# A landmark softmax in a convolution phase: maximum subtracted and rows summed on VectorE, one exponential of 256 columns on ScalarE

## The chip, the cores and the metric

One Trainium2 chip, all 8 of its cores. Each core runs the same program. The time is the device time of the slowest core, in microseconds (us). A core has five engines that run their own instruction streams in order and meet at semaphores: TensorE (PE; its weight loads are shown as PEld), VectorE (DVE), ScalarE (ACT), GpSimd (POOL) and SyncE (SP, which here only issues DMAs).

## The reference, cut to what matters

Two layers, each added to its input after a group normalisation `_gn`. The first is a convolution whose 3x3 taps depend on the image. The second is an attention with 64 landmarks ("Nystrom" attention). The change lies in the softmax of the landmark scores, `attn2`:

```python
x = x + _L0_conv_ref(_gn(x), ...)          # 32 images of 128 x 48 x 48
x = x + _L1_conv_ref(_gn(x), ...)

# in _L1_conv_ref: b = 32 images, h = 8 heads, d = 16, m = 64 landmarks, n = 2304, l = n // m
q_land = q.reshape(b, h, m, l, d).mean(axis=3)
k_land = k.reshape(b, h, m, l, d).mean(axis=3)
sim2 = jnp.einsum('bhid,bhjd->bhij', q_land, k_land)
attn2 = jax.nn.softmax(sim2, axis=-1)
attn2_inv = moore_penrose_pinv(attn2)      # starts from z = attn2.T / (max column sum * max row sum), over all images
out = attn1 @ attn2_inv @ (attn3 @ v)
```

`moore_penrose_pinv` divides by a maximum over all images and heads. So every core needs `attn2` of all 32 images before its inverse can begin, and every core computes the whole first layer. Each core then does the inverse and the attention for 4 images of its own.

## The kernel before

There are three phases: `phase_conv` (to about 370 us), then `phase_pinv`, then `phase_attention`. The change is in `phase_conv`.

`phase_conv` walks over the 32 images in turns. Each engine has a function `one(t)` that is called for t = -3 to 34 and does, in a fixed order written out by hand, the pieces of several images that are due in turn t. Image t+3 is loaded and read for the first time, t+2 gets its statistics and its tap weights, t+1 is convolved, t gets its output and residual, t-2 its landmarks (`landmarks`, `landmarks_out`), and t-3 its landmark scores and their softmax. So the softmax of image 0 falls in turn 3 and that of image 31 in turn 34. From turn 30 on there is no image left for the tap weights (`tap_factors`, `tap_weights`, `dynamic_weights`), and the turns get shorter. Nothing reorders the instructions: the order in each `one(t)` and the semaphores decide everything.

What the following parts name, by line of the kernel before:

- DVE, in the order of a turn: `residual` 0 and 1 (L303), `statistics` (L309 to L314), a first third of `maxima` (L322), `scale` (L330 to L340; it waits for POOL's `rstd`, L245; from turn 30 on it begins with L338 instead of L330), `score_max` (L366), `residual` 2 and 3 (L303), `landmark_sums` (L356), `tap_factors` (L346 to L351), `softmax_factor` (L371), the rest of `maxima`. In every fourth turn from turn 7 on there is also `column_max` between residual 0 and 1.
- ACT: `image_mean`, `x1_mean_`, three `f_out` (L454), `x1_square` (L439), `softmax_exp` (L480), `y_out` (L462), `image_square` (L428), `y_out`, `dynamic_weights` (L467; it waits for PE's `tap_weights`, L583, which waits for DVE's `tap_factors`), `landmarks_out` (L472, the tile `qk`).
- POOL: `spread_keys` (L254, for the next scores; it waits for L472; for the last four images QL and KL at L251 and L252 come first), `x1_half_1` (L234), `rstd` (L245), `x1_half_2` (L240; it is behind a wait for DVE's `scale`), `image_half` (L227), `normalise` (L260; it waits for DVE's `softmax_factor`), and in turns 0 to 7 a memset of 128x512 behind it. The next turn's `spread_keys` follows.
- PE: `scores` writes the 256 score columns of an image (4 pairs of heads by 64) into PSUM, `pL[:, 256:512]`. `landmarks` (L592) writes columns 64 to 192 of the same bank, and waits for the semaphore `l_exp` of the softmax before.

The softmax of one image before the change has these steps. DVE reduces each group of 64 score columns to its negated maximum `nmx`, 128x4 (L366). ACT runs four exponentials of 64 columns, each with one column of `nmx` as its bias, and each with an accumulated sum written to `SM` (L480; the trace shows four ACTIVATE and four accumulator reads). DVE takes the reciprocal `RC` of the four sums (L371). POOL multiplies (L260).

Of the kernel before, what the change touches and what calls it, by code (L numbers as in the profile page):

```python
# [7 lines left out]
ALU = mybir.AluOpType  # L8
ACT = mybir.ActivationFunctionType
AX = mybir.AxisListType  # L10
# [10 lines left out]
LM = 64  # L21
SEG = N // LM
PAIRS = NH // 2
# [52 lines left out]
def build(nc, x, tables, weights, skew, consts, out):  # L76

    with ExitStack() as whole:
# [27 lines left out]
        XD, BD = ([sb(whole, f"{n}{j}", [128, PAIRS, 2 * LM]) for j in range(SLOTS)] for n in ("XD", "BD"))  # L106

        phase_conv(nc, locals())


# [12 lines left out]
def phase_conv(nc, g):  # L123
# [5 lines left out]
    wq, wk, X1, XALL, QL, KL, R2, NM2, SM, RC, RM = (  # L129
        g[n] for n in ("wq", "wk", "X1", "XALL", "QL", "KL", "R2", "NM2", "SM", "RC", "RM"))  # L130
    gmat = K[:, K_G:K_G + 128]
    with ExitStack() as ph:
        t_ = lambda name, shape, dt=F32: sb(ph, "c_" + name, shape, dt)
# [25 lines left out]
        sum1, sum2 = t_("sum1", [C, LM, SEG // 2]), t_("sum2", [C, LM, SEG // 4])  # L159
        lsum, xl = t_("lsum", [C, 2, LM]), t_("xl", [C, LM])  # L160
        qk, kbd = t_("qk", [128, 2, LM]), t_("kbd", [128, NH, LM])
        nmx, ex = t_("nmx", [128, PAIRS]), t_("ex", [128, PAIRS, LM])

        x_loaded = [s(f"x_loaded{r}") for r in range(XRING)]
        k_loaded, t_loaded, w_loaded, zeroed, bias_ps, bias_ready = (s(n) for n in ("k_loaded", "t_loaded", "w_loaded", "zeroed", "bias_ps", "bias_ready"))
# [5 lines left out]
        l_xl, l_land, l_qk, l_kbd, l_sim, l_max, l_exp, l_rc, l_xs, col_ready, col_max = (  # L171
            s("l_" + n) for n in ("xl", "land", "qk", "kbd", "sim", "max", "exp", "rc", "xs", "col_ready", "col_max"))
# [4 lines left out]
        pS, pL = PS[:, 6], PS[:, 7]  # L177
# [13 lines left out]
        def rounds(one):  # L191

            for t in range(-3, B + 3):
                one(t)
# [3 lines left out]
        @block.sync  # L198
        def _(sp):
            def load(b):  # L200
                if b >= XRING:
                    sp.wait_ge(resid, OGR * (b - XRING + 1))
                sp.dma_start(X[:, b % XRING, :], x[b]).then_inc(x_loaded[b % XRING], 16)

            load(0)
            sp.dma_start(K[:], g["consts"]).then_inc(k_loaded, 16)
            sp.dma_start(T[:], g["tables"]).then_inc(t_loaded, 16)
            load(1)
            sp.dma_start(g["W"][:], g["weights"]).then_inc(w_loaded, 16)
            for b in range(2, B):  # L210
                load(b)
# [84 lines left out]
        def _(dve):  # L296
            v = nc.vector
# [65 lines left out]
            def score_max(l):  # L363

                dve.wait_ge(l_sim, l + 1)
                v.tensor_reduce(nmx[:], pL[:, 256:512].rearrange("p (a j) -> p a j", a=PAIRS), axis=AX.X, op=ALU.max, negate=True).then_inc(l_max, 1)  # L366

            def softmax_factor(y):

                dve.wait_ge(l_exp, y + 1)  # L370
                v.reciprocal(RC[:, y, :], SM[:, y, :]).then_inc(l_rc, 1)  # L371

            def column_max(j):
# [9 lines left out]
            def one(t):  # L383
# [13 lines left out]
                if here(t - 3):  # L397
                    score_max(t - 3)
# [9 lines left out]
                if here(t - 3):  # L408
                    softmax_factor(t - 3)
# [8 lines left out]
        @block.scalar  # L418
        def _(act):
            a = nc.scalar  # L420

            act.wait_ge(zeroed, 1)

            def image_square(u):

                act.wait_ge(x_loaded[u % XRING], 16 * (u // XRING + 1))
                src = X[:, u % XRING, :]
                a.activation(junk[:, u % 2], src, ACT.Square, scale=N ** -0.5, accum_out=st[:, u % 2, 2:3])  # L428

            def image_mean(u):  # L430

                act.wait_ge(x_half, u + 1)
                a.activation(junkm[:, u % 2], hx[:], ACT.Copy, scale=1.0 / N, accum_out=st[:, u % 2, 0:1]).then_inc(x_mean, 1)

            def x1_square(b):

                act.wait_ge(resid, OGR * (b + 1))
                src = X1[:, b % MINE, :]
                a.activation(junk1[:, b % 2], src, ACT.Square, scale=N ** -0.5, accum_out=st[:, b % 2, 3:4]).then_inc(x1_squared, 1)  # L439

            def x1_mean_(b):

                act.wait_ge(x1_sums, b + 1)
                a.activation(junkl[:, b % 2], lsum[:, b % 2, :], ACT.Copy, scale=1.0 / N, accum_out=st[:, b % 2, 1:2]).then_inc(x1_mean, 1)

            def f_out(m, c):

                act.wait_ge(f_ready, FCH * m + c + 1)
                if c == 0:
                    act.wait_ge(n_t, m + 1)  # L450
                    if m >= 1:
                        act.wait_ge(conv_ready, 2 * m)
                per = BLOCKS // FCH
                a.activation(FP[:, per * c:per * (c + 1), 1:WW + 1], PS[:, f_bank(c), F_COLS[c]].rearrange("p (i w) -> p i w", w=WW),  # L454
                             ACT.Relu, bias=fb[:, m % 2:m % 2 + 1]).then_inc(f_evac, 1)

            def y_out(m, half):

                act.wait_ge(conv_ready, 2 * m + half + 1)
                if m >= 2 and half == 0:  # L460
                    act.wait_ge(out_ready, 2 * (m - 1))
                a.copy(Y[:, m % 2, YCOLS * half:YCOLS * (half + 1)], PS[:, Y_BANK + half, Y_COLS]).then_inc(y_ready, 1)  # L462

            def dynamic_weights(n):

                act.wait_ge(n_wps, n + 1)
                a.activation(Wd[:, n % 2, :], pS[:, 256:256 + TAPCOLS], ACT.Relu).then_inc(n_w, 1)  # L467

            def landmarks_out(l):

                act.wait_ge(l_land, l + 1)
                a.copy(qk[:], pL[:, 64:64 + 2 * LM].rearrange("p (t j) -> p t j", t=2)).then_inc(l_qk, 1)  # L472

            def softmax_exp(y):

                act.wait_ge(l_max, y + 1)
                if y >= 1:
                    act.wait_ge(l_xs, y)
                for p in range(PAIRS):
                    last = a.activation(ex[:, p, :], pL[:, 256 + LM * p:256 + LM * (p + 1)], ACT.Exp, bias=nmx[:, p:p + 1],  # L480
                                        accum_out=SM[:, y, p:p + 1])
                last.then_inc(l_exp, 1)

            def one(t):

                if here(t + 2):
                    image_mean(t + 2)
                if here(t - 2):
                    x1_mean_(t - 2)
                if here(t + 1):  # L490
                    for c in range(FCH):
                        f_out(t + 1, c)
                if here(t - 1) and t < B:
                    x1_square(t - 1)
                if here(t - 3):
                    softmax_exp(t - 3)
                if here(t + 1):
                    y_out(t + 1, 0)
                if here(t + 3):
                    image_square(t + 3)  # L500
                if here(t + 1):
                    y_out(t + 1, 1)
                if here(t + 2):
                    dynamic_weights(t + 2)
                if here(t - 2):
                    landmarks_out(t - 2)
                if t == B - 1:
                    x1_square(t)

            rounds(one)  # L510

        @block.tensor
        def _(pe):
# [71 lines left out]
            def landmarks(l):  # L585

                pe.wait_ge(l_xl, l + 1)
                if l == 0:
                    pe.wait_ge(w_loaded, 16)
                if l >= 1:  # L590
                    pe.wait_ge(l_exp, l)
                mm(pL[:, 64:64 + LM], wq, xl[:], start=True, stop=True)  # L592
                mm(pL[:, 64 + LM:64 + 2 * LM], wk, xl[:], start=True, stop=True).then_inc(l_land, 1)

# [27 lines left out]
            def one(t):  # L622

                if here(t):
                    out_half(t, 0)
                if here(t + 1):
                    f_chunk(t + 1, 0)
                if here(t) and sums_due(t):
                    column_sums(t // 4 - 1)
                if here(t + 1):  # L630
                    f_chunk(t + 1, 1)
                if here(t + 2) or here(t - 2):
                    group_stats(t)
                if here(t + 1):
                    f_chunk(t + 1, 2)
                if here(t):
                    out_half(t, 1)
                if here(t - 3):
                    scores(t - 3)
                if here(t + 1):  # L640
                    conv_half(t + 1, 0)
                if here(t + 2):
                    select(t + 2)
                if here(t + 1):
                    conv_half(t + 1, 1)
                if here(t - 2):
                    landmarks(t - 2)
                if here(t + 2):
                    tap_weights(t + 2)
                if t == B + 2:  # L650
                    column_sums(B // 4 - 1)
# [977 lines left out]
```

## Time and profile before

| | |
|---|---|
| time, 3 runs | 841.41 us median (840.11 to 842.25) |
| the profiled execution | 840.3 us, its slowest core's span 838.5 us |
| the other cores' spans in it | 835.6 to 838.3 us |
| busy share of the span | PE 87%, DVE 74%, ACT 70%, POOL 46% |
| the phase with the change | from the start to about 370 us |

All cores do the same work in `phase_conv`, and their spans are within 0.4% of each other. The rows further down are from the slowest core. Two habits of the trace matter in reading them. The time behind a start is the duration of that instruction, and the next instruction of the same engine can start a little before it ends. And the number in square brackets is the time that the engine sat idle just before, with the instruction that ended the wait.

### The profile page before, as it was taken

The numbers are of one execution on the slowest core, as the hardware profiler recorded it, in microseconds if no ns is written. First come the engines' busy times: TensorE is split into PE (matmuls) and PEld (weight loads), VectorE is DVE, ScalarE is ACT, GpSimd is POOL, SyncE is SP. The second block draws the span as 40 slices with busy tenths as digits, with TensorE's granted clock in tenths as the row PEclk, the third lists the DMA queues.
The fourth block names the chain that finished last, engine by engine and source line by source line (L and its number), as shares of the span: only waits on it lengthen the run. The fifth ranks groups of instructions, "written<-read, shape, count | busy, mean of one in ns | idle before, by whom it ended". The sixth has DMA issues, their size and how long they took to land. (4 is left out here: it accounts for less than half of the span.)

```text
span 838.5 us, 16451 instructions; the slowest of 8 cores (835.6 to 838.5 us)
## 1 busy us (share of the span) xinstructions
PE 728.4 (87%) x6022; PEld 409.4 (49%) x6022; DVE 620.7 (74%) x1211; ACT 587.4 (70%) x1351; POOL 381.7 (46%) x323
## 2 busy tenths in 40 slices
PE   1998889898989898358977899999999999999996
PEld 0444444444444444238875554446544555446542
DVE  3798889888888887539997474775747584676856
ACT  3799999999999997427977567745667367654541
POOL 3488888888888887427722042002400033002300
PEclk9999999999999999559998999999999999999998
DMA  8333444444333320000002000001000100001001
GB/s 266 135 115 114 117 117 125 125 124 129 118 114 114 114 59 1 1 0 2 2 1 57 1 2 1 0 1 59 1 1 1 48 10 1 1 1 57 1 1 57
DMA packets 8191, 45.97 MB, mean 55 GB/s; under 512 B 688, under 2 KB 2992, under 8 KB 3632
## 3 DMA queue, kind: packets, MB, share of 16 engines
q1 hardware_dynamic: 8112, 44.92, 17.2%
q8 instruction: 49, 0.80, 0.4%
q14 instruction: 30, 0.25, 0.1%
HBM read 40.20 MB, written 4.72 MB: 54 GB/s over the span
## 5 line engine op out<-in xcount | busy, mean ns | idle before, releaser
L553 PE MATMUL PS<-c_FP,c_Wd 128*64 128x288 f32 x768 | 106.5, 411 | 0.7 <-ACT c_FP L454 0.7
L303 DVE SCALAR_TENSOR_TENSOR X<-PS,c_bias_o,c_X 128x576 f32<-128x576 f32 x128 | 98.3, 802 | 1.8 <-PE PS L522 1.8
L1128 DVE TENSOR_REDUCE pm<-PS 128x1 f32<-128x384 f32 x96 | 50.3, 553 | 59.9 <-PE PS L1472 59.6
L322 DVE TENSOR_REDUCE c_raw<-c_X 128x3 f32<-128x768 f32 x96 | 86.9, 929 | 0.2 <-issue 0.2
L227 POOL TENSOR_TENSOR c_hx<-c_X 128x1152 f32<-128x1152 f32 x32 | 84.2, 2633 | 3.8 <-DVE c_wcs L335 3.5
L540 PE MATMUL PS<-c_X,c_wcs 128*32 128x384 f32 (+1 forms) x768 | 78.3, 498 | 1.2 <-ACT c_FP L454 0.5
L1232 ACT ACTIVATE E<-PS 128x384 f32<-128x384 f32 x96 | 45.2, 493 | 43.3 <-PE PS L1404 43.2
L1119 DVE TENSOR_REDUCE M<-PS 128x8 f32<-128x512 f32 x72 | 49.4, 687 | 33.4 <-PE PS L1368 33.1
L1224 ACT ACTIVATE E<-PS 128x512 f32<-128x512 f32 x72 | 43.0, 597 | 43.3 <-PE PS L1344 42.8
L234 POOL TENSOR_TENSOR c_sum<-X 128x1152 f32<-128x1152 f32 x31 | 71.0, 2290 | 4.9 <-issue 4.6
L1098 POOL TENSOR_TENSOR E<-E 128x512 f32<-128x512 f32 x32 | 43.1, 1347 | 66.0 <-ACT E L1224 66.0
L428 ACT ACTIVATE c_junk<-c_X 128x2304 bf16<-128x2304 f32 x32 | 68.8, 2150 | 1.8 <-DMA c_X<-in_x 1.0
L1154 DVE RECIPROCAL rec<-PS 128x384 f32<-128x384 f32 x24 | 61.2, 2549 | 10.7 <-PE PS L1436 10.7
L553 PEld LDWEIGHTS PS<-c_FP,c_Wd 128*64 128x64 f32 x768 | 51.5, 135 | 34.6 <-ACT c_FP L454 3.3
L439 ACT ACTIVATE c_junk<-X 128x2304 bf16<-128x2304 f32 x32 | 67.7, 2116 | 0.0
L454 ACT ACTIVATE c_FP<-PS,c_fb 128x384 f32<-128x384 f32 x96 | 53.6, 605 | 17.4 <-PE PS L540 17.3
L522 PE MATMUL PS<-c_Y,c_T 32*128 32x288 f32 x512 | 56.0, 451 | 1.3 <-DVE X L303 1.3
L1054 POOL TENSOR_TENSOR KBDA<-KL,K 64x256 f32<-64x256 f32 x4 | 2.4, 607 | 118.4 <-PE PS L1404 118.2
L240 POOL TENSOR_TENSOR c_sum<-c_sum 128x576 f32<-128x576 f32 x31 | 40.5, 1307 | 33.4 <-DVE c_wcs L335 33.1
L480 ACT ACTIVATE c_ex<-PS,c_nmx 128x64 f32<-128x64 f32 x128 | 38.4, 313 | 22.8 <-DVE c_nmx L366 22.8
L1344 PE MATMUL PS<-QBDA,kTA 128*128 128x256 f32 x144 | 47.5, 412 | 1.3 <-ACT RES L1240 1.3
L1462 PE MATMUL PS<-XN,W 128*128 128x384 f32 x96 | 43.4, 534 | 5.7 <-ACT VP L1260 2.9
(199 smaller groups left out, 1742.5 us busy)
## 6 DMA issues: line engine op xcount, KB each, us to landing
c_X<-in_x SPq DMA_DIRECT2D x32, 1152.0 KB, 6.3
out<-X SPq DMA_DIRECT2D x3, 1152.0 KB, 4.2
out<-X SPq DMA_DIRECT2D x1, 768.0 KB, 3.3
c_T<-in_tables SPq DMA_DIRECT2D x1, 609.5 KB, 10.7
TM<-in_skew SPq DMA_DIRECT2D x1, 512.0 KB, 6.5
TNP<-in_skew SPq DMA_DIRECT2D x1, 512.0 KB, 7.4
out<-X SPq DMA_DIRECT2D x1, 384.0 KB, 2.3
K<-in_consts SPq DMA_DIRECT2D x1, 377.0 KB, 8.9
```

The lines of the kernel that those rows point to most:

```text
L227: p.tensor_tensor(hx[:], X[:, u % XRING, 0:N // 2], X[:, u % XRING, N // 2:N], ALU.add).then_inc(x_half, 1)
L234: p.tensor_tensor(sum1[:], seg[:, :, 0:SEG // 2], seg[:, :, SEG // 2:SEG], ALU.add)
L303: v.scalar_tensor_tensor(out_rows(X1[:, b % MINE, :], half, par), PS[:, O_BANK + par:O_BANK + par + 3:2, 0:YCOLS].rearrange("p h (i w) -> ...
L322: v.tensor_reduce(raw2[:, n % 2, KK * k:KK * (k + 1)], part, axis=AX.XY, op=ALU.max)
L428: a.activation(junk[:, u % 2], src, ACT.Square, scale=N ** -0.5, accum_out=st[:, u % 2, 2:3])
L439: a.activation(junk1[:, b % 2], src, ACT.Square, scale=N ** -0.5, accum_out=st[:, b % 2, 3:4]).then_inc(x1_squared, 1)
L454: a.activation(FP[:, per * c:per * (c + 1), 1:WW + 1], PS[:, f_bank(c), F_COLS[c]].rearrange("p (i w) -> p i w", w=WW), ACT.Relu, bias=fb[ ...
L522: last = mm(PS[:, O_BANK + q, 0:YCOLS], wfz[rows, q, :], Y[rows, b % 2, YCOLS * half:YCOLS * (half + 1)], start=True, stop=True)
L540: last = mm(dst[:, WW * (first - per * c):WW * (last_ - per * c)], wcs[:, m % 2, :], rows[:, r0:r0 + 2 * (last_ - first) - 1:2, :], start= ...
L553: last = mm(PS[64 * h:64 * (h + 1), Y_BANK + half, Y_COLS], Wd[:, m % 2, 64 * dx:64 * (dx + 1)], FP[:, i0:i0 + 2 * per - 1:2, dx:dx + WW], ...
L1128: v.tensor_reduce(pm3[:, p, c:c + 1], PS[:, AUX[bank], 0:CW], axis=AX.X, op=ALU.max).then_inc(aux_free[bank], 1)
L1154: v.reciprocal(rec[:], PS[:, den, 0:CW])
```

## The change

`score_max` gets a second instruction: behind a drain, DVE adds the negated maximum to the 256 score columns and writes the result to a new SBUF tile `shifted` (128x4x64). The semaphore `l_max` is now raised by this addition. `softmax_exp` becomes one ACTIVATE of 256 columns from `shifted` without bias and without accumulated sum. `softmax_factor` sums the 64 columns of each group on DVE (a reduction from `ex` into `SM`), drains, and then takes the reciprocal. PE's `landmarks` waits for `l_max` in place of `l_exp`. The drain is an instruction of its own that holds DVE until its earlier writes are done; the listings of order below don't show it.

```diff
-        nmx, ex = t_("nmx", [128, PAIRS]), t_("ex", [128, PAIRS, LM])
+        nmx, ex, shifted = t_("nmx", [128, PAIRS]), t_("ex", [128, PAIRS, LM]), t_("shifted", [128, PAIRS, LM])
...
             def score_max(l):
                 dve.wait_ge(l_sim, l + 1)
-                v.tensor_reduce(nmx[:], pL[:, 256:512].rearrange("p (a j) -> p a j", a=PAIRS), axis=AX.X, op=ALU.max, negate=True).then_inc(l_max, 1)
+                v.tensor_reduce(nmx[:], pL[:, 256:512].rearrange("p (a j) -> p a j", a=PAIRS), axis=AX.X, op=ALU.max, negate=True)
+                v.drain()
+                v.tensor_tensor(shifted[:], pL[:, 256:512].rearrange("p (a j) -> p a j", a=PAIRS),
+                                nmx[:].unsqueeze(2).to_broadcast([128, PAIRS, LM]), ALU.add).then_inc(l_max, 1)
             def softmax_factor(y):
                 dve.wait_ge(l_exp, y + 1)
+                v.tensor_reduce(SM[:, y, :], ex[:], axis=AX.X, op=ALU.add)
+                v.drain()
                 v.reciprocal(RC[:, y, :], SM[:, y, :]).then_inc(l_rc, 1)
...
-                for p in range(PAIRS):
-                    last = a.activation(ex[:, p, :], pL[:, 256 + LM * p:256 + LM * (p + 1)], ACT.Exp, bias=nmx[:, p:p + 1],
-                                        accum_out=SM[:, y, p:p + 1])
-                last.then_inc(l_exp, 1)
+                a.activation(ex[:], shifted[:], ACT.Exp).then_inc(l_exp, 1)
...
                 if l >= 1:
-                    pe.wait_ge(l_exp, l)
+                    pe.wait_ge(l_max, l)
```

Below the changed lines the line numbers of the new kernel are 5 higher on DVE and ACT's part, and 2 higher on PE's and after.

DVE in the middle of a turn, before, from the maximum to the reciprocal (`c_` marks the tiles of `phase_conv`; PS is PSUM; the brackets name the semaphores waited for):

```order
L340 TENSOR_SCALAR c_xl<-c_lsum,c_gseg,c_r 128x64
L366 TENSOR_REDUCE c_nmx<-PS 128x4 [waits l_sim]
L303 SCALAR_TENSOR_TENSOR X<-PS,c_bias_o,c_X 128x12x48 [waits out_ready] x2
L356 TENSOR_REDUCE c_lsum<-c_sum 128x64 [waits x1_half]
L346 TENSOR_TENSOR c_fb<-PS,c_T 128x1 [waits n_sel]
L347 TENSOR_TENSOR PS<-PS,c_T 18x128
L349 SCALAR_TENSOR_TENSOR PS<-PS,c_T 18x128
L351 TENSOR_TENSOR c_T<-PS,c_T 18x128
L371 RECIPROCAL RC<-SM 128x4 [waits l_exp]
```

And now:

```order
L340 TENSOR_SCALAR c_xl<-c_lsum,c_gseg,c_r 128x64
L366 TENSOR_REDUCE c_nmx<-PS 128x4 [waits l_sim]
L368 TENSOR_TENSOR c_shifted<-PS,c_nmx 128x256
L303 SCALAR_TENSOR_TENSOR X<-PS,c_bias_o,c_X 128x12x48 [waits out_ready] x2
L356 TENSOR_REDUCE c_lsum<-c_sum 128x64 [waits x1_half]
L346 TENSOR_TENSOR c_fb<-PS,c_T 128x1 [waits n_sel]
L347 TENSOR_TENSOR PS<-PS,c_T 18x128
L349 SCALAR_TENSOR_TENSOR PS<-PS,c_T 18x128
L351 TENSOR_TENSOR c_T<-PS,c_T 18x128
L374 TENSOR_REDUCE SM<-c_ex 128x4 [waits l_exp]
L376 RECIPROCAL RC<-SM 128x4
```

The addition L368 stands ahead of everything from the residuals to the tap factors, and the reduction L374 stands behind the tap factors and ahead of the reciprocal, where it takes over the wait for `l_exp`.

ACT around the exponentials of a turn, before:

```order
L439 ACTIVATE c_junk,c_st<-X 128x2304 [waits resid]
L480 ACTIVATE c_ex,SM<-PS,c_nmx 128x64 [waits l_xs,l_max]
L480 ACTIVATE c_ex,SM<-PS,c_nmx 128x64 x3
L462 COPY c_Y<-PS 128x288 [waits out_ready,conv_ready]
L428 ACTIVATE c_junk,c_st<-c_X 128x2304 [waits x_loaded3]
L462 COPY c_Y<-PS 128x288 [waits conv_ready]
L467 ACTIVATE c_Wd<-PS 128x192 [waits n_wps]
L472 COPY c_qk<-PS 128x128 [waits l_land]
```

And now:

```order
L444 ACTIVATE c_junk,c_st<-X 128x2304 [waits resid]
L484 ACTIVATE c_ex<-c_shifted 128x256 [waits l_xs,l_max]
L467 COPY c_Y<-PS 128x288 [waits out_ready,conv_ready]
L433 ACTIVATE c_junk,c_st<-c_X 128x2304 [waits x_loaded3]
L467 COPY c_Y<-PS 128x288 [waits conv_ready]
L472 ACTIVATE c_Wd<-PS 128x192 [waits n_wps]
L477 COPY c_qk<-PS 128x128 [waits l_land]
```

Four exponentials have become one, in the same place; all that stands around it has kept its order and its waits.

## Rows read from the trace of the kernel before

**Rows 1.** Busy time by engine (PE, PEld, DVE, ACT, POOL), clock, DMA, GB/s; turns 8 to 28.
```profile
111.00:323.00 212.00, 189.69 (x2104) 96.92 (x2100) 187.14 (x488) 197.38 (x484) 177.72 (x127) 1.00 0.36 108
```

**Rows 2.** Timeline of DVE, one turn: start us, duration us, what, idle before.
```profile
201.92 0.30 DVE L330 TENSOR_SCALAR c_XS<-c_raw,c_gm,c_r 128x18 f32<-128x18 f32 x1 [0.85 <-POOL c_r L245]
...
202.60 0.31 DVE L340 TENSOR_SCALAR c_xl<-c_lsum,c_gseg,c_r 128x64 f32<-128x64 f32 x1
202.82 0.41 DVE L366 TENSOR_REDUCE c_nmx<-PS 128x4 f32<-128x256 f32 x1
203.15 1.53 DVE L303 SCALAR_TENSOR_TENSOR X<-PS,c_bias_o,c_X 128x576 f32<-128x576 f32 x2
...
205.33 0.28 DVE L347 TENSOR_TENSOR PS<-PS,c_T 18x128 f32<-18x128 f32 x1
205.69 0.29 DVE L349 SCALAR_TENSOR_TENSOR PS<-PS,c_T 18x128 f32<-18x128 f32 x1
...
206.26 0.15 DVE L371 RECIPROCAL RC<-SM 128x4 f32<-128x4 f32 x1
...
212.00 0.30 DVE L330 TENSOR_SCALAR c_XS<-c_raw,c_gm,c_r 128x18 f32<-128x18 f32 x1 [0.85 <-POOL c_r L245]
```

**Rows 3.** Timeline of ACT, the same turn.
```profile
203.27 0.31 ACT L480 ACTIVATE c_ex<-PS,c_nmx 128x64 f32<-128x64 f32 x1 [0.18 <-DVE c_nmx L366]
...
204.44 0.41 ACT L462 COPY c_Y<-PS 128x288 f32<-128x288 f32 x1
...
207.11 0.37 ACT L467 ACTIVATE c_Wd<-PS 128x192 f32<-128x192 f32 x1
```

**Rows 4.** Timeline of all engines, from turn 29 into turn 30.
```profile
322.88 0.30 DVE L330 TENSOR_SCALAR c_XS<-c_raw,c_gm,c_r 128x18 f32<-128x18 f32 x1 [1.71 <-POOL c_r L245]
...
327.22 0.15 DVE L371 RECIPROCAL RC<-SM 128x4 f32<-128x4 f32 x1
...
327.55 0.61 POOL L260 TENSOR_TENSOR XALL<-c_ex,RC 128x256 f32<-128x256 f32 x1 [2.25 <-DVE RC L371]
...
327.97 0.33 ACT L467 ACTIVATE c_Wd<-PS 128x192 f32<-128x192 f32 x1 [1.50 <-PE PS L583]
...
328.63 1.04 POOL L254 TENSOR_TENSOR c_kbd<-c_qk,c_pmask 128x512 f32<-128x512 f32 x1 [0.47 <-ACT c_qk L472]
...
332.82 0.15 DVE L338 COPY R<-c_r 128x1 f32<-128x1 f32 x1 [2.12 <-POOL c_r L245]
```

**Rows 5.** Timeline of all engines, turns 30 and 31.
```profile
337.00 0.61 POOL L260 TENSOR_TENSOR XALL<-c_ex,RC 128x256 f32<-128x256 f32 x1 [2.76 <-DVE RC L371]
...
337.70 0.24 POOL L251 TENSOR_SCALAR QL<-c_qk 128x64 f32<-128x64 f32 x1
...
342.68 1.27 POOL L240 TENSOR_TENSOR c_sum<-c_sum 128x576 f32<-128x576 f32 x1 [0.16 <-issue]
342.75 1.26 DVE L340 TENSOR_SCALAR c_xl<-c_lsum,c_gseg,c_r 128x64 f32<-128x64 f32 x1
```

**Rows 6.** Timeline of all engines, turn 3, the first with a softmax.
```profile
60.24 0.30 DVE L330 TENSOR_SCALAR c_XS<-c_raw,c_gm,c_r 128x18 f32<-128x18 f32 x1 [0.85 <-POOL c_r L245]
...
65.19 0.61 POOL L260 TENSOR_TENSOR XALL<-c_ex,RC 128x256 f32<-128x256 f32 x1
...
66.23 1.04 POOL L254 TENSOR_TENSOR c_kbd<-c_qk,c_pmask 128x512 f32<-128x512 f32 x1
...
70.42 0.30 DVE L330 TENSOR_SCALAR c_XS<-c_raw,c_gm,c_r 128x18 f32<-128x18 f32 x1 [0.95 <-POOL c_r L245]
```

**Rows 7.** Timeline of all engines, turn 32.
```profile
353.01 0.42 DVE L366 TENSOR_REDUCE c_nmx<-PS 128x4 f32<-128x256 f32 x1
...
354.80 0.18 DVE L371 RECIPROCAL RC<-SM 128x4 f32<-128x4 f32 x1 [1.36 <-ACT c_ex L480]
...
354.91 0.66 PE L592 MATMUL PS<-c_xl,W 128*128 128x64 f32 x2 [1.94 <-ACT c_ex L480]
...
356.49 0.24 POOL L251 TENSOR_SCALAR QL<-c_qk 128x64 f32<-128x64 f32 x1 [0.73 <-ACT c_qk L472]
```

## The prediction, made before the changed kernel ran

> **What bounds the kernel now.** I read the view by stretches first, over the turns that repeat, 111 to 323 us [rows 1]. ACT is busy 197.4 of 212 us, PE 189.7, DVE 187.1, POOL 177.7, at full clock. Four engines between 84% and 93% mean that no engine alone sets the turn; a loop through several does. So next I followed one turn in the timeline. DVE's L330 starts at 201.92 and again at 212.00 [rows 2]: a turn is 10.08 us. DVE's only idle time in it is the 0.85 us before L330, where it waits for POOL's L245. ACT waits 0.18 us for the maximum L366 [rows 3], runs the four exponentials in 1.17 us (203.27 to 204.44), and comes to L467 at 207.11, 5.19 us after L330.
>
> To see which way through the loop is tight I looked for a turn in which ACT has less to do. Turn 29 is that turn, since no new image is squared there [rows 4]. ACT's L467 waits 1.50 us for PE's L583, which waits for the tap factors that DVE finishes just ahead of L371. From L330 (322.88) to L467 (327.97) it is 5.09 us by this way of DVE and PE. In the turn at 202 us ACT came only 0.10 us later. From L467 it goes on to L472, POOL's L254 (328.63, 5.75 us after L330), L234, L245, and DVE's next turn (332.82), 4.19 us after L254. The whole is 9.94 us. **So the repeating turn has two ways of nearly one length:** by DVE, PE, ACT's L467 and POOL 9.94 us, and with ACT's own work in place of DVE's and PE's 10.08 us. Shortening ACT can win 0.14 us a turn at most. Anything put on DVE between L330 and the tap factors lengthens the other way.
>
> **The change part by part.** *ACT:* four exponentials with their accumulator reads (1.17 us) become one of 256 columns. 192 columns take 0.33 us [rows 4] and 288 take 0.41 [rows 3], so about 0.39, of which some 0.1 lies beside the next instruction: ACT is relieved of about 0.9 us. By the paragraph above at most 0.14 of this is worth anything.
>
> *The addition (L368).* It has 256 columns from PSUM and SBUF. The nearest rows are a TENSOR_TENSOR of 128 columns, 0.28 us, and L303 with 576, 1.53 us for two, some 0.80 each [rows 2]. Between them 256 columns come to 0.42. Undrained, the instruction behind L366 starts 0.33 us after it, 0.08 before it ends; drained, L349 starts 0.36 after L347, 0.08 after that has ended. So the addition starts 0.49 us after L366 and lets go of DVE at 0.83 instead of 0.33: +0.50 us, ahead of residuals and tap factors.
>
> *The sum (L374).* The row L366, the same operation with the same columns from PSUM, says 0.42; with a drain behind it, +0.50 us, ahead of the reciprocal but behind the tap factors. Its wait for `l_exp` costs nothing in a full turn: the exponential ends some 2.3 us after L330, and DVE gets there at 4.8. For either instruction the ends are 0.29 us (128 columns) and 0.80 (576); below nothing is excluded, since each is an instruction more. I take the values between, as 256 is nearer to the 128 and L366 has the very columns.
>
> *Could POOL hold them up?* A row shows such a stall: L340, 0.31 us in the full turn [rows 2], takes 1.26 where POOL's L240 runs beside it [rows 5]. The addition will run beside L240. L240 is let go as soon as L335, just ahead of L340, has ended, so L303 runs beside it too, with operands in PSUM and SBUF as the addition has; its pair is done in 1.53 us, with no stall of 1 us in it. I put in nothing. The Trainium skill's page "SBUF — State Buffer", section "Who interferes with whom", says that a VectorE instruction with at most one SBUF input and outside the two-port modes does not contend with GpSimd; by that rule the sum stays as it is, and by L340's row taken for the addition it would be the rival priced below.
>
> *The loop in a full turn.* POOL's L254 now has two things to come after. By the tap factors, PE and ACT it is 5.75 + 0.50 = 6.25 us after L330. By the reciprocal it is: L371 4.34 after L330 [rows 4] + 1.00 = 5.34; L260 0.33 later (327.22 to 327.55) = 5.67; the next POOL instruction 0.70 behind L260 where its own wait is long over (337.00 to 337.70) [rows 5] = 6.37. The second way decides: the turn is 6.37 + 4.19 = **10.56 us, 0.48 more**. DVE alone needs 10.08 - 0.85 + 1.00 = 10.23 us, so it does not bind. PE's wait for `l_max` (1.8 us after L330) ends earlier than the old one for the exponentials (2.5, at 204.44). ACT gets `l_max` 0.5 us later than before and is covered, since it now has 0.9 us to spare.
>
> *Turns 8 to 28:* 21 turns, +0.48 each: +10.1 us. *Turns 3 to 7* have POOL's memset between L260 and L254, which makes 1.04 us of the 0.70 (65.19 to 66.23) [rows 6]: 5.67 + 1.04 + 4.19 = 10.90 against 10.18, five times: +3.6. *Turn 29* goes from 9.94 to 10.56: +0.6. *Turns 30 and 31:* L260 waits for the reciprocal, and POOL goes on from it without a gap (L251 0.70 behind) [rows 5], so both new DVE steps count: +1.0 each, +2.0. *Turns 32 and 33:* here PE's `landmarks` waits 1.94 us for the exponentials [rows 7], and the new wait lets it go earlier. From L366: before, the reciprocal comes at 1.79 us and L251 at 3.48. Now the addition runs from 0.49 to 0.91, the exponential from 0.95 to 1.35, the sum from 1.40, the reciprocal at 1.90; L260 at 2.23 and L251 at 2.93. By `landmarks` L251 could come at 2.64 (0.15 + 1.58 behind the addition instead of the exponentials). So 0.55 is gained, twice: -1.1. *Turn 34:* the reciprocal 0.1 later. The phases behind only move.
>
> **The sum:** 10.1 + 3.6 + 0.6 + 2.0 - 1.1 + 0.1 = +15.3 us. The profiled execution took 840.3 us (span 838.5), so 855.6. The median of the three runs is 1.1 us above that execution; against it I say 856.7.
>
> **The rivals.** *(1) Faster: ACT, the busiest engine, sets the turn.* Then a turn loses 1.17 us, gets 0.30 for the new exponential and 0.50 for the later `l_max`: -0.37 in 27 turns, -10 us, +1 at the end: 832 us. It decides if the way by DVE and PE has over 0.5 us to spare. For it speaks ACT's 93%; against it turn 29, where that way alone takes 9.94 us. The Trainium skill's page "VectorE: DVE Perf Modes", section "The TRN2 errata", says that ScalarE pays a fixed latency for each instruction and larger tiles spread it; the four exponentials of 64 columns in 1.17 us agree, and by that rule alone this rival would hold. *(2) The way by the reciprocal is not the longer one,* because POOL goes on sooner or the sum is cheap: the turn is 6.25 + 4.19 = 10.44, 21 x 0.36, some 1.5 for the early turns and 1 at the end: 851 us. With both instructions at the 128-column end (+0.37 each) 10.30 and 849 us. *(3) The addition waits for L240,* as L340 does: it would start after 2.4 us instead of 1.4, +1.0 in each of 27 turns more: 884 us. Both at the 576-column end gives 878. *(4) Only DVE's own time binds,* since POOL's order slides into slack that I don't see: 10.23 us and a little more with `column_max`, +0.2 in 26 turns and +1.6 at the end: 848 us. *(5) The added DVE time is hidden in the 0.85 us of idle after all:* 841 us.
>
> **How the numbers follow.** Forecast 0.62 (852 to 862), rival (2) 0.18, (4) 0.05, (3) and dear instructions 0.07, (5) 0.04, (1) 0.04. Within 0.3% of the median, about what a measurement of this kernel can tell from no change, lies (5); faster is (1); slower is all else, 0.92. The range 848 to 864 holds the forecast and rival (2), 0.80 and a part of (4).
>
> **What would show it.** In the new profile a full turn on DVE is about 10.56 us, L368 takes 0.42 and L374 0.42, the next instruction behind L366 and L368 starts 0.83 after L366. ACT waits over 0.4 us for PE's L583 in every turn. POOL's L260 waits for the reciprocal, and L254 starts 0.7 behind L260 with no wait for `qk`. Turns 32 and 33 are shorter than before. The prediction falls if a turn stays at 10.1 us or less, if L368 takes over 0.8 us, or if POOL's L254 still waits for `qk`.

## The result: 854.6 us instead of 841.4, and the profile after

The changed kernel takes 854.58 us (median of 4 runs, 854.22 to 854.77) against 841.44 us. The ratio is 1.0157, with an interval of 1.014 to 1.0175. Some executions of any of these kernels are some per cent longer, with a lower clock on one die, and are left out of all times here and below.

The profiled execution took 854.22 us, with a span of 852.4 us on its slowest core. Before it was 838.5 us, so 13.9 us have to be found. The first lines of the profile page show where not to look: ACT has become lighter by 24.6 us, and DVE heavier by 25.2 (562.8 after 587.4, and 645.9 after 620.7).

```profile
PE 732.1 (86%) x6022; PEld 411.6 (48%) x6022; DVE 645.9 (76%) x1275; ACT 562.8 (66%) x1127; POOL 382.6 (45%) x323
```

What tells is the start of L330 (L338 from turn 30 on) in DVE's timeline, turn by turn. A turn runs from L330 to the next L330 and has the number t of its first; a full turn is one of turns 8 to 28. `column_max` stands ahead of L330, so it falls into turns 6, 10, 14 and so on, and into five full turns. The table has the sums over the stretches that the prediction used, for the slowest core of each profiled execution.

| stretch | before, us | after, us | difference | predicted |
|---|---|---|---|---|
| to turn 3 | 60.24 | 60.54 | +0.3 | 0 |
| turns 3 to 7 | 50.96 | 54.42 | +3.5 | +3.6 |
| turns 8 to 28 | 211.68 | 220.30 | +8.6 | +10.1 |
| turns 29 to 32 | 36.04 | 37.99 | +2.0 | +2.1 |
| turn 33 to the end of the span | 479.58 | 479.15 | -0.4 | -0.5 |
| sum | 838.5 | 852.4 | +13.9 | +15.3 |

The first and the last stretch differ among the cores of one execution by more than these two differences: turn 3 starts at 58.4 to 60.4 us before and at 58.8 to 61.0 after, and the last stretch takes 478.1 to 479.6 us before and 477.8 to 479.2 after. So that they nearly cancel, as the prediction had it, is chance. The other three stretches are those of the change.

Turns 8 to 28 are the stretch of [rows 1], now 8.6 us longer. ACT is idle there for 38 us instead of 15, DVE for 17 instead of 25, and TensorE's granted clock is no longer 1.00 throughout:

```profile
115.00:335.30 220.30, 192.31 (x2106) 98.63 (x2104) 203.31 (x530) 182.03 (x337) 178.36 (x126) 0.98 0.29 103
```

One full turn after the change, from the timeline of all engines (start, duration, what, idle before). It answers to [rows 2 to 4].

```profile
198.57 0.30 DVE L330 TENSOR_SCALAR c_XS<-c_raw,c_gm,c_r 128x18 f32<-128x18 f32 x1 [0.33 <-POOL c_r L245]
...
199.46 0.42 DVE L366 TENSOR_REDUCE c_nmx<-PS 128x4 f32<-128x256 f32 x1
199.96 0.43 DVE L368 TENSOR_TENSOR c_shifted<-PS,c_nmx 128x256 f32<-128x256 f32 x1
200.30 1.53 DVE L303 SCALAR_TENSOR_TENSOR X<-PS,c_bias_o,c_X 128x576 f32<-128x576 f32 x2
200.42 0.42 ACT L484 ACTIVATE c_ex<-c_shifted 128x256 f32<-128x256 f32 x1 [0.70 <-DVE c_shifted L368]
...
203.41 0.40 DVE L374 TENSOR_REDUCE SM<-c_ex 128x4 f32<-128x256 f32 x1
...
203.88 0.18 DVE L376 RECIPROCAL RC<-SM 128x4 f32<-128x4 f32 x1
204.16 0.33 ACT L472 ACTIVATE c_Wd<-PS 128x192 f32<-128x192 f32 x1 [0.63 <-PE PS L585]
204.24 0.61 POOL L260 TENSOR_TENSOR XALL<-c_ex,RC 128x256 f32<-128x256 f32 x1 [0.65 <-DVE RC L376]
...
204.82 1.04 POOL L254 TENSOR_TENSOR c_kbd<-c_qk,c_pmask 128x512 f32<-128x512 f32 x1
...
209.01 0.30 DVE L330 TENSOR_SCALAR c_XS<-c_raw,c_gm,c_r 128x18 f32<-128x18 f32 x1 [0.34 <-POOL c_r L245]
```

The turn is 10.44 us (198.57 to 209.01). L303 starts 0.84 us behind L366, where it was 0.33. ACT now waits twice, 0.70 us for the addition and 0.63 us for PE's L585, that is for the tap factors. POOL waits 0.65 us for the reciprocal. And L254 starts 6.25 us after L330, with no idle time recorded ahead of it.

The view of waits over turns 8 to 28 has the same as sums (us in total, times, longest):

```profile
POOL XALL L260 <- DVE RC L376: 14.1, 21, 1.0
ACT c_Wd L472 <- PE PS L585: 13.7, 21, 1.2
ACT c_ex L484 <- DVE c_shifted L368: 13.2, 20, 0.8
...
POOL c_kbd L254 <- ACT c_qk L477: 0.2, 1, 0.2
```

In the early turns POOL's memset stands between L260 and L254, 1.04 us from start to start, as in [rows 6]; the turn is 10.88 us there.

```profile
66.19 0.61 POOL L260 TENSOR_TENSOR XALL<-c_ex,RC 128x256 f32<-128x256 f32 x1 [0.66 <-DVE RC L376]
66.75 0.52 POOL L291 MEMSET XD<- 128x512 f32 x1
67.23 1.04 POOL L254 TENSOR_TENSOR c_kbd<-c_qk,c_pmask 128x512 f32<-128x512 f32 x1
```

At the end, turn 32 answers to [rows 7]: from L366 the reciprocal comes at 1.90 us (1.79 before), and POOL's L251 at 2.96 (3.48 before).

```profile
367.86 0.42 DVE L366 TENSOR_REDUCE c_nmx<-PS 128x4 f32<-128x256 f32 x1
...
368.94 0.66 PE L594 MATMUL PS<-c_xl,W 128*128 128x64 f32 x2 [1.12 <-DVE c_shifted L368]
...
369.76 0.18 DVE L376 RECIPROCAL RC<-SM 128x4 f32<-128x4 f32 x1
...
370.82 0.24 POOL L251 TENSOR_SCALAR QL<-c_qk 128x64 f32<-128x64 f32 x1
```

### The profile page after: what moved, and what is told of

The parts are those of the page before. It is cut to its first block and busy times, and to the rows that moved or that the text cites. A ratio compares the mean times of both kernels' runs of the same rounds, so it can differ in the third digit from the quotient of the medians.

```text
span 852.4 us, 16355 instructions; the slowest of 8 cores (849.0 to 852.4 us)
## 1 busy us (share of the span) xinstructions
PE 732.1 (86%) x6022; PEld 411.6 (48%) x6022; DVE 645.9 (76%) x1275; ACT 562.8 (66%) x1127; POOL 382.6 (45%) x323
## 5 line engine op out<-in xcount | busy, mean ns | idle before, releaser
L303 DVE SCALAR_TENSOR_TENSOR X<-PS,c_bias_o,c_X 128x576 f32<-128x576 f32 x128 | 98.7, 808 | 0.6 <-PE PS L524 0.6
L542 PE MATMUL PS<-c_X,c_wcs 128*32 128x384 f32 (+1 forms) x768 | 82.0, 520 | 1.1 <-ACT c_FP L459 0.5
L240 POOL TENSOR_TENSOR c_sum<-c_sum 128x576 f32<-128x576 f32 x31 | 40.4, 1303 | 33.4 <-DVE c_wcs L335 33.1
L585 PE MATMUL PS<-c_T 18*128 18x192 f32 x64 | 19.5, 384 | 32.7 <-DVE c_T L351 32.7
```

The costliest lines, as they stand in the source:

```text
L303: v.scalar_tensor_tensor(out_rows(X1[:, b % MINE, :], half, par), PS[:, O_BANK + par:O_BANK + par + 3:2, 0:YCOLS].rearrange("p h (i w) -> ...
L542: last = mm(dst[:, WW * (first - per * c):WW * (last_ - per * c)], wcs[:, m % 2, :], rows[:, r0:r0 + 2 * (last_ - first) - 1:2, :], start= ...
```

## The experiments

The result left one question: which of the two ways through the turn holds it at 10.44 us, the one by the addition, tap factors, PE and ACT, or the one by the reciprocal and POOL? A rival needs neither of them: that any time added to DVE counts, wherever it stands.

### The sum left out

```diff
+            p.memset(SM[:], 64.0)
...
-                v.tensor_reduce(SM[:, y, :], ex[:], axis=AX.X, op=ALU.add)
-                v.drain()
                 v.reciprocal(RC[:, y, :], SM[:, y, :]).then_inc(l_rc, 1)
```

> The changed kernel without the sum on VectorE and its drain (the row sums are left out; the reciprocal is taken of a constant 64). Theory A (two ways through the turn: one by the addition, the tap factors, PE and ScalarE, one by the reciprocal and GpSimd's multiplication, and they tie at 10.44 us): the full turn stays at 10.44 us because the addition alone holds it there; turns 3 to 7 fall from 10.88 to 10.44 us (5 x 0.44 = 2.2 us); turns 30 and 31 fall by 0.5 us each, turns 32 to 34 by 0.3 to 0.5 us; about 850 us in all. Theory B (the time added to VectorE counts wherever it stands): the full turn falls by 0.5 us to 9.95 us, about 841 us. Theory C (the way by the reciprocal alone decides, as the recorded sum had it): the turn falls until the other way stops it, 10.44 us at the least, which the changed kernel already has, so C cannot be told from A here but by the run with a spare instruction ahead of the sum.

Measured: 851.49 us, ratio 1.0116 (1.0101 to 1.0132). From the timeline (line numbers on DVE and behind are off by one from the changed kernel's):

```profile
197.16 0.30 DVE L331 TENSOR_SCALAR c_XS<-c_raw,c_gm,c_r 128x18 f32<-128x18 f32 x1
...
202.33 0.61 POOL L260 TENSOR_TENSOR XALL<-c_ex,RC 128x256 f32<-128x256 f32 x1 [0.16 <-DVE RC L375]
202.74 0.33 ACT L471 ACTIVATE c_Wd<-PS 128x192 f32<-128x192 f32 x1 [0.42 <-PE PS L584]
203.41 1.04 POOL L254 TENSOR_TENSOR c_kbd<-c_qk,c_pmask 128x512 f32<-128x512 f32 x1 [0.47 <-ACT c_qk L476]
...
207.59 0.30 DVE L331 TENSOR_SCALAR c_XS<-c_raw,c_gm,c_r 128x18 f32<-128x18 f32 x1 [0.82 <-POOL c_r L245]
```

The turn is 10.43 us: half a microsecond of DVE's time is gone, and the full turn has not moved. POOL's L254 now waits 0.47 us for `qk`, so here the way by the tap factors alone holds the turn. DVE's idle time grows by what was taken away (0.82). The early turns fell from 10.88 to 10.44 us. So the 3 us that the sum costs are in the early turns and in turns 30 to 34, and not in the 21 full ones, which take 221.2 us together here and 220.3 in the changed kernel. The rival has fallen.

### The addition left out

```diff
-                v.drain()
-                v.tensor_tensor(shifted[:], pL[:, 256:512]..., nmx[:]..., ALU.add).then_inc(l_max, 1)
...
-                a.activation(ex[:], shifted[:], ACT.Exp).then_inc(l_exp, 1)
+                for p in range(PAIRS):
+                    last = a.activation(ex[:, p, :], pL[:, 256 + LM * p:256 + LM * (p + 1)], ACT.Exp, bias=nmx[:, p:p + 1])
+                last.then_inc(l_exp, 1)
...
-                    pe.wait_ge(l_max, l)
+                    pe.wait_ge(l_exp, l)
```

The semaphore `l_max` is raised by the maximum again.

> The kernel before with the sum moved to VectorE, and no addition: four exponentials of 64 columns with the maximum as bias but without the accumulated sum, PE's old wait. Theory A: the way by the tap factors is as before (9.94 us), the way by the reciprocal is 4.34 + 0.50 + 0.33 + 0.58 + 4.19 = 9.94 us too, and ScalarE is relieved of the four accumulator reads, so the full turn is 9.94 to 10.0 us instead of 10.08; turns 3 to 7 take 10.4 us instead of 10.18; turns 30 and 31 lose 0.5 us each; about 840 us in all, within 2 us of the kernel before. Theory B: half of the loss is the sum's, the turn is about 10.25 us and the time about 848 us.

Measured: 841.36 us, ratio 0.9997 (0.9988 to 1.0007), no difference from the kernel before. A full turn in the timeline:

```profile
203.93 0.30 DVE L330 TENSOR_SCALAR c_XS<-c_raw,c_gm,c_r 128x18 f32<-128x18 f32 x1 [0.34 <-POOL c_r L245]
205.28 0.93 ACT L482 ACTIVATE c_ex<-PS,c_nmx 128x64 f32<-128x64 f32 x4 [0.20 <-DVE c_nmx L366]
206.08 0.42 ACT L464 COPY c_Y<-PS 128x288 f32<-128x288 f32 x1
...
209.09 0.61 POOL L260 TENSOR_TENSOR XALL<-c_ex,RC 128x256 f32<-128x256 f32 x1 [0.16 <-DVE RC L373]
209.68 1.04 POOL L254 TENSOR_TENSOR c_kbd<-c_qk,c_pmask 128x512 f32<-128x512 f32 x1
...
213.87 0.30 DVE L330 TENSOR_SCALAR c_XS<-c_raw,c_gm,c_r 128x18 f32<-128x18 f32 x1 [0.34 <-POOL c_r L245]
```

The turn is 9.94 us, the length of turn 29 in [rows 4], where ACT had little to do. It is 0.14 us less than before, although DVE carries 0.5 us more. Without accumulator reads the four exponentials take 0.80 us instead of 1.17, and the turn is down to the way by the tap factors that turn 29 showed, so relieving ACT brings 0.14 us and no more. On the other side the early turns take 10.39 us instead of 10.19, and turns 30 and 31 half a microsecond more each; so it comes out even.

### One spare reduction at three places

Three kernels, each the changed one with a reduction of 256 constant columns on DVE that nothing reads, 0.33 us from its start to the next one's. It stands right behind the addition, right ahead of the sum, or right behind the reciprocal.

```diff
+                v.tensor_reduce(spare[:], K[:, 0:256].rearrange("p (a j) -> p a j", a=PAIRS), axis=AX.X, op=ALU.max)
```

> The changed kernel with one spare reduction of 256 constant columns on VectorE in each turn with a softmax, right behind the addition and ahead of the residuals and the tap factors (undrained, so some 0.33 us of VectorE; nothing reads its result). Theory A: it stands on both ways, the full turn goes from 10.44 to 10.77 us, turns 3 to 7 to 11.2 us, turns 30 and 31 by 0.33 us, turns 32 to 34 not; about 864 us. Theory B: the same.

> The changed kernel with the same spare reduction behind the tap factors and ahead of the sum, so on the way by the reciprocal alone. Theory A (the two ways tie): the full turn goes from 10.44 to 10.70 to 10.77 us, turns 3 to 7 to 11.2 us, turns 30 to 34 by 0.33 us each; 862 to 865 us. Theory D (the way by the tap factors alone decides and the other has room): the full turn rises by less than 0.2 us, 856 to 860 us. If the sum's place is free, here it would show.

> The changed kernel with the spare reduction (0.33 us of VectorE a turn) behind the reciprocal, so on neither of the two ways. Theory A: VectorE's remaining idle time ahead of L330, 0.33 us in a full turn, takes it; the full turn stays within 0.05 us of 10.44, only the turns with the column maximum (six, 10.49 us, no idle time left) rise, to about 10.8 us; 855 to 858 us. Theory B (the time on VectorE counts wherever it stands): +0.33 us in 29 turns as with the other two places, 864 us.

| place | full turn, us | with `column_max` | turns 3 to 7 | time, us |
|---|---|---|---|---|
| none (changed kernel) | 10.44 | 10.49 | 10.88 | 854.6 |
| ahead of residuals and taps | 10.77 | 10.82 | 11.21 | 866.4, ratio 1.0293 (1.0278 to 1.0308) |
| behind the taps, ahead of the sum | 10.74 | 10.82 | 11.21 | 865.0, ratio 1.028 (1.0264 to 1.0295) |
| behind the reciprocal | 10.49 | 10.82 | 10.89 | 857.3 and 859.4 |

The same instruction costs 0.33 us at the first place, 0.30 at the second, and 0.05 at the third. There only the five full turns with `column_max` rise by 0.33; the expectation counted six. With the spare ahead of the sum, POOL is what holds the turn (DVE's L375 is the sum and L377 the reciprocal there):

```profile
215.87 0.30 DVE L330 TENSOR_SCALAR c_XS<-c_raw,c_gm,c_r 128x18 f32<-128x18 f32 x1 [0.28 <-POOL c_r L245]
...
221.50 0.18 DVE L377 RECIPROCAL RC<-SM 128x4 f32<-128x4 f32 x1
...
221.85 0.61 POOL L260 TENSOR_TENSOR XALL<-c_ex,RC 128x256 f32<-128x256 f32 x1 [0.98 <-DVE RC L377]
...
222.43 1.04 POOL L254 TENSOR_TENSOR c_kbd<-c_qk,c_pmask 128x512 f32<-128x512 f32 x1
...
226.61 0.30 DVE L330 TENSOR_SCALAR c_XS<-c_raw,c_gm,c_r 128x18 f32<-128x18 f32 x1 [0.32 <-POOL c_r L245]
```

L254 is 6.56 us after L330 instead of 6.25, and 0.58 behind L260. Since 0.33 us on this way alone lengthens the turn by 0.30, the two ways in the changed kernel differ by 0.03 us: they tie. With the spare behind the reciprocal DVE has no idle time left ahead of L330, and its own work becomes the third bound, 10.48 us:

```profile
167.91 0.30 DVE L330 TENSOR_SCALAR c_XS<-c_raw,c_gm,c_r 128x18 f32<-128x18 f32 x1
...
173.30 0.39 DVE L377 TENSOR_REDUCE c_spare<-K 128x4 f32<-128x256 f32 x1
...
178.39 0.30 DVE L330 TENSOR_SCALAR c_XS<-c_raw,c_gm,c_r 128x18 f32<-128x18 f32 x1
```

### TensorE's old wait

```diff
-                    pe.wait_ge(l_max, l)
+                    pe.wait_ge(l_exp, l)
```

> The changed kernel with TensorE's old wait: landmarks waits for the exponential instead of the maximum's semaphore. Full turns stay at 10.44 us. In turns 32 and 33 (5.91 us each in the changed kernel, 6.44 before) the landmark products start 0.45 us later, but GpSimd's way by the reciprocal covers most of it: 0.15 us more each by Theory A. If the gain at the end comes from TensorE's new wait alone, these turns go back to 6.4 us.

One execution: 856.5 us. Turns 32 and 33 take 6.06 us each instead of 5.91: 0.15 us more, as expected.

```profile
371.58 0.66 PE L594 MATMUL PS<-c_xl,W 128*128 128x64 f32 x2 [1.57 <-ACT c_ex L484]
371.96 0.18 DVE L376 RECIPROCAL RC<-SM 128x4 f32<-128x4 f32 x1
...
373.16 0.24 POOL L251 TENSOR_SCALAR QL<-c_qk 128x64 f32<-128x64 f32 x1 [0.24 <-ACT c_qk L477]
```

So the end's gain is not the new wait's alone. Of 0.53 us a turn the wait brings 0.15. The rest comes with the shorter exponential, which takes some 0.4 us and so lets the products go sooner even under the old wait. It needn't be a single one: in the run without the addition, with four exponentials without accumulated sums and the old wait, turn 32 takes 6.08 us.

### The memsets moved out of the softmax turns

```diff
-                if 0 <= t < len(blocks):
-                    p.memset(blocks[t][:], 0.0)
+                for j in range(2 * (t + 3), min(2 * (t + 4), len(blocks))):
+                    p.memset(blocks[j][:], 0.0)
```

> The changed kernel with GpSimd's eight memsets moved from turns 0 to 7 to turns -3 to 0. Theory A: they stand on the way by the reciprocal between the multiplication and the next keys; without them turns 3 to 7 fall from 10.88 to 10.44 us, 5 x 0.44 = 2.2 us, to about 852.4 us. Theory D (the way by the tap factors alone decides): no change, 854.6 us.

```profile
61.29 0.30 DVE L330 TENSOR_SCALAR c_XS<-c_raw,c_gm,c_r 128x18 f32<-128x18 f32 x1 [0.76 <-POOL c_r L245]
71.74 0.30 DVE L330 TENSOR_SCALAR c_XS<-c_raw,c_gm,c_r 128x18 f32<-128x18 f32 x1 [0.34 <-POOL c_r L245]
```

Turns 3 to 7 fell to 10.45 us on every core, 2.2 us in all, as the way by the reciprocal demands. But the time didn't: 854.5, 855.7 and 856.0 us, ratio 1.0167 (1.0151 to 1.0183). Turn 2 became 0.44 us longer on all cores (10.16 to 10.21 instead of 9.73), with POOL's L240 issued 0.44 us later there. The rest lies in what the slowest core does elsewhere. The spans of the eight cores are 851.2 us on the mean in the profiled execution of the changed kernel and 849.9 here, so the edit shows there. But the time is the slowest core's, and that core began turn 3 0.75 us later than the changed kernel's and took 480.4 us from turn 33 on, where the other seven took 477.8 to 478.2. Why that core took longer, no run shows.

### A version made of what the runs favour

The kernel before, with the sum on DVE and exponentials without accumulator for images 0 to 25, the changed form with its wait for images 29 and 30 alone, and the memsets moved as above.

```diff
+        ONE, SUMMED = (29, 30), (*range(26), 29, 30)
...
+                if l in ONE:
+                    v.drain()
+                    last = v.tensor_tensor(shifted[:], ...)
...
+                if y in SUMMED:
+                    v.tensor_reduce(SM[:, y, :], ex[:], axis=AX.X, op=ALU.add)
+                    v.drain()
...
+                if y in ONE:
+                    last = a.activation(ex[:], shifted[:], ACT.Exp)
+                else:
+                    for p in range(PAIRS):
+                        sums = {} if y in SUMMED else dict(accum_out=SM[:, y, p:p + 1])
+                        last = a.activation(ex[:, p, :], ..., ACT.Exp, bias=nmx[:, p:p + 1], **sums)
...
+                    pe.wait_ge(l_max if l - 1 in ONE else l_exp, l)
```

> The kernel before with what the runs favour. Images 0 to 25: four exponentials without accumulated sum, sum on VectorE (as in the run without the addition, 9.94 us a full turn). Images 29 and 30 (turns 32 and 33): the changed form, with TensorE's new wait. The others as before. GpSimd's eight memsets of the inverse's blocks move from turns 0 to 7 to turns -3 to 0, where GpSimd waits over 3 us. Theory A: turns 3 to 7 take 9.95 us instead of 10.19 (-1.2 us), turns 8 to 28 on the mean 9.99 to 10.0 instead of 10.08 (-1.8 us), turns 32 and 33 5.9 instead of 6.44 (-1.05 us): about 837.3 us, 0.5% faster than before. If the memsets cost at the start what they gain, about 838.5 us.

Measured: 837.6 to 839.35 us in four runs, ratio 0.9964 (0.9951 to 0.9978): faster than both kernels. Turns 3 to 7 take 9.95 us, a full turn 9.93, and turns 32 and 33 5.92:

```profile
201.89 0.30 DVE L331 TENSOR_SCALAR c_XS<-c_raw,c_gm,c_r 128x18 f32<-128x18 f32 x1 [0.34 <-POOL c_r L246]
211.82 0.30 DVE L331 TENSOR_SCALAR c_XS<-c_raw,c_gm,c_r 128x18 f32<-128x18 f32 x1 [0.34 <-POOL c_r L246]
```

The middle of the four, 838.5 us, is the time expected for the case that the memsets cost at the start what they gain, and turn 2 is longer by 0.45 us here too. What each of its edits brings is read from its turns.

## Why the prediction held, and where it missed

The forecast was 856.7 us in a range of 848 to 864; the time is 854.6. The way of reading was right, one step of the sum was not. No engine alone set the turn, and turn 29 [rows 4] showed the way by the tap factors bare.

- *The addition, +0.50 us ahead of the tap factors: as measured.* L368 takes 0.424 to 0.426 us in all 32 turns (0.42 said), L303 starts 0.84 behind L366 (0.83 said), and the run without the addition has the full turn back at 9.94 us.
- *The sum, +0.50 us: a little less.* L374 takes 0.40 us in a full turn where 0.42 was said.
- *"The next POOL instruction 0.70 behind L260": this step failed.* The 0.70 was read from turn 30, where L251, a TENSOR_SCALAR, follows [rows 5]. In a full turn L254 follows, and it starts 0.58 behind. So the way by the reciprocal was not 0.12 us longer than the other; the spare reduction shows them 0.03 us apart. "The second way decides: 10.56 us" was 10.44, the number of rival (2). Of 2.5 us too much (21 turns by 0.12) 1.1 came back, by luck, in turns that were not foreseen: 0.8 in turn 25, described in the last section, and the rest mostly in five turns with `column_max`. The cause of the 0.12 us wasn't tried; the two rows differ in the operation that follows.
- *The early turns, 10.90 us: 10.88.* There the memset follows L260, and 1.04 us was read from just that pair.
- *Turn 29, +0.6: +0.5,* by the same 0.12. *Turns 30 and 31, +1.0 each:* +0.99 and +1.00. *Turns 32 and 33, -0.55 each:* -0.53 and -0.52. *Turn 34, +0.1:* the reciprocal 1.90 us behind L366 instead of 1.79.
- *DVE's own time doesn't bind:* so in the full turns, but not in the five of them with `column_max`. They take 10.48 to 10.50 us, and L330 has no idle time behind any of them.
- *No stall of the addition behind POOL's L240: right.* The two overlap in every full turn, and L368 keeps its 0.42 us, while L340 beside L240 still takes 1.26 to 1.29 us in turns 30 and 31. By the rule of the Trainium skill's page "SBUF — State Buffer", section "Who interferes with whom", the addition was not to be held up, and the trace agrees.
- *Rival (1), ACT sets the turn:* its premise on ACT held, four exponentials of 1.17 us became one that frees ACT after 0.33. The Trainium skill's page "VectorE: DVE Perf Modes", section "The TRN2 errata", says that a fixed cost for each instruction is spread by larger tiles, and the trace agrees in part: of the 0.84 us less, 0.37 were the accumulator reads (1.17 against 0.80 us in the run without the addition) and 0.47 came with one instruction in place of four. What fell is that ACT's time was the turn's: ACT gained 0.84 us a turn and waits for them now.

## What to carry to other kernels

When several engines are busy nine tenths, look for the turn in which one of them is excused (a first or last one): it shows the second longest way bare, and that is what a relief of the busiest engine can win. Price an added instruction by the ways on which it stands, not by its engine's idle share; a spare instruction at two or three places of a turn measures that. And take the gap between two instructions from a row with just that pair, since a tie of two ways is decided by a tenth of a microsecond.

## What the runs showed of the hardware that was not expected

TensorE's granted clock was 1.00 in turns 0 to 29 of the kernel before, and it isn't in the changed one: 0.98 over turns 8 to 28. It falls in single turns, 7, 21 and 25, to 0.84 or 0.85 on the mean of the turn. Turns 7 and 21 keep their length, 10.87 and 10.43 us. Turn 25 takes 11.23 us instead of 10.44. There DVE's L349 came 0.43 us late, with nothing to wait for that the profile shows (on all eight cores), and PE stood 1.58 us ahead of L585, where it stood 1.22 in turn 24. Then PE ran at 0.50, the lower of its two levels of 1.2 and 2.4 GHz, and DVE's L309 had to wait for it:

```profile
297.29 0.29 DVE L349 SCALAR_TENSOR_TENSOR PS<-PS,c_T 18x128 f32<-18x128 f32 x1 [0.43 <-issue]
...
297.98 0.47 PE L585 MATMUL PS<-c_T 18*128 18x192 f32 x1 [1.58 <-DVE c_T L351]
...
302.27 0.16 DVE L309 COPY c_gm<-PS 128x2 f32<-128x2 f32 x1 [0.62 <-PE PS L570]
```

The microsecond from 299 to 300, in the view by stretches:

```profile
299.00:300.00 1.00, 1.00 (x9) 0.20 (x8) 1.00 (x2) 1.00 (x3) 0.82 (x2) 0.50 1.05 442
```

The late instruction and the clock can be told apart by other runs. In the two kernels whose full turn is 9.94 us the clock stayed at 1.00 up to turn 29; in one of them, without the addition, DVE's L351 came 0.43 us late in turn 9, and the turn took 10.29 us, 0.35 more. So of the 0.79 us in turn 25 about 0.35 go with the late instruction, by this estimate, and 0.44 with the lower clock. With the spare ahead of the tap factors, turns 18, 22 and 26 took 11.8 to 12.0 us instead of 10.82, at a clock of 0.86. They are turns with `column_max`, which waited 0.9 to 1.0 us for PE's L614 in each, and no instruction of DVE came late there. In five other full turns of that kernel the clock was 0.84 and the length as usual, 10.75 or 10.76 us. So a lower clock cost 0.4 to 1.1 us in the turns in which DVE then waited for PE, and nothing in the seven others named here. What made the clock fall was not tried.
